# Two experts in one block of 256 rows: padding to 128 rows instead of 256 in a fused graph and expert kernel

## The chip, the cores and the metric

One core of one Trainium2 chip. The metric is the device time of one execution in microseconds; the time before is the median of three runs.

## What is computed

The reference takes `x` (32 batches of 256 tokens of 128 values) and `adj` (256x256) through four residual layers, each behind a layer norm:

```
x = x + graph0(layernorm(x))     # A_hat @ x, 128->256, batch norm, relu, 256->128, batch norm
x = x + experts0(layernorm(x))   # a second layer norm, 8 experts, the best 2 of each token
x = x + graph1(layernorm(x))     # two graph products, then LSTMs over windows of 1, 2, 3 and 4 tokens
x = x + experts1(layernorm(x))   # 8 experts, the best 2 of each token
```

An expert is `gelu(x @ W1[e] + b1[e]) @ W2[e] + b2[e]` with 128 -> 512 -> 128 values. Each of the 8192 tokens goes through its two best experts alone, so each expert layer has 16384 rows of work, sorted by expert.

## The kernel before

**Tiles and groups.** The 8192 tokens are 64 tiles of 128. For an expert layer they are cut into three groups (`GROUPS`: 8, 24 and 32 tiles in layer 0; 24, 24 and 16 in layer 1). For each group the kernel finds each token's two experts (the *prep* of the group: steps PG, PS, PL, PT, PX, PR, PC, PW of the order), gives each of its rows a slot so that the rows of one expert stand together, and scatters the rows to these slots in DRAM (step Z: 8 indirect DMAs on POOL, L661). The rows of each expert are padded up to a whole **block** of `BLK = 256`, so that a block has one expert, whatever the counts are. The number of blocks of a group is therefore the worst case, `(rows + 8 * 255) // 256`: 15, 31, 39, 31, 31 and 23, together 170. All of them are worked through in every run; `ids` tells the expert of each.

**A block** is loaded by a transposing DMA on SP (L537), and then takes three steps:

- Ua and Ub, `up(n, hp)` (L854 to L856): each makes 2 of the 4 parts of the hidden layer, with 3 f16 matmuls of 256 columns for each part (weights high x rows high, weights high x rows low, weights low x rows high). ACT follows with `gelu(n, hp)` (L1159), 2 activations of 256 columns.
- D, `down(n)` (L870): 8 fp32 matmuls of 128 columns, for 2 halves of 128 rows and 4 parts. DVE adds the bias in `result(n)` (L1604), and SP stores the block (L555).

PE, ACT and DVE each read the block's expert into a register from `ids` (`load_expert_id`, L480) and use it to address weights and biases. In a profile such register work is seen as TENSOR_LOAD, FUSED_REGOPS, ALU_OP and MOVE of the engine's sequencer (PEldq, ACTq, DVEq). In the rows of the program's order it is TENSOR_LOAD, ISA and REGISTER_ALU.

After the last block of a group POOL gathers each token's two results (step Y, L676, 8 indirect DMAs for 4 tiles), and DVE adds them to `x_tok` (step K, L1616). At most four such chunks are in flight: Y of chunk q waits for K of chunk q - 4.

**The second graph layer** runs in 8 units of 8 tiles: steps F1 to F5 (graph products), 11 LSTM steps, each GA (gate matmuls on PE, L934 to L946, tanh on ACT, L1206) and H (DVE), and T (adding the unit to `x_tok`, L1705). It is a chain: each LSTM step needs the last one.

**The order** of all this is the string `ORDER`, one letter a step, read by `step_order()`. A dot is the next step of `main_steps()` (preps and units), `x` is the next half of a block (Ua or Ub, with D of the block before it after Ub), z is Z, y is Y, k is K, v exchanges an expert's weights for those of layer 1, and s is the statistics of a unit. Every engine issues its part of each step in this one order. Blocks of layer 0 fill the time beside prep 2 and units 0 to 3, and blocks of layer 1 the time beside units 4 to 7. The last group can only be prepared after unit 7.

Of the kernel before, what the change touches and what calls it, by code (L numbers as in the profile page):

```python
# [25 lines left out]
BLK = 256  # L26
GROUPS = ((0, 0, 8), (0, 8, 32), (0, 32, 64), (1, 0, 24), (1, 24, 48), (1, 48, 64))
# [6 lines left out]
NBMAX = max(BLOCKS)  # L34
# [3 lines left out]
KMAX = GMAX * P // BLK  # L38
# [31 lines left out]
class Chain:  # L70
# [24 lines left out]
    def leave(self, count):  # L95
# [4 lines left out]
ORDER = ("............................z.....z....x..xx.xx.z.xzz.z.zxxxx......xx.xx.x.x.xxx..x..x..x.x...xx..x."  # L100
         "x.x....xxz..y.xx.xxxxxxxx.yxxxxxkxxzkxxxzxs.xx.zxz..zzx..xxxxxxxxxxxxxzx.x.xxx.x.xx..xxx.zx.xxxxxxxx"
         "x.xx.x.y...xyyxxx..yxxk..xx..xkx.xs.xx.....k.x..xx..xx..x..x..xk..x..xxx..xs.x.xx..x..xx.x.....x..xx"
         "y..xx..xk.x.xxx..xx..x..xxxy..k..xx..x..xxx.xx.x..x..xs...x.xx...x....x.x...xx.xxxz......x..xzx..xx."
         ".x.zxz.yy....vvy..k.z.vv..kz.v.s..vv..v.k...y..xx..xxx..k..xx....xy..xxx..x..x.y.xxs.yx.xx.x.k...k.x"
         "..xx..xx.y.kx.x.xxkx..xx..x..xxx..x..x..x..xx..x.x.xs..x............x...x.xzzzzxz.x.s....x..xx..xzx."
         "...xx..x..x..xxx..x....x.x.xx.x.y...y.x..xx.y.xykx..y..xxx..x..xkx..xxx..x..kx..x..xxx.xx.xx.....x.."
         ".x..x...xx.xyxxxxxxxxxxxkzxxzxkxxxxxxxzzxxxxxxyxxxxyykxxxyxxxxxxxykxxxxxxxxxxxxxxxxxxxxxkxkxxkyxxxxx"
         "xxx.ykkkyyykkk")


def main_steps():
# [67 lines left out]
def graph_moe_kernel(nc, x, adj, L0_gnn_W1, L0_gnn_b1, L0_gnn_g1, L0_gnn_be1, L0_gnn_W2, L0_gnn_b2, L0_gnn_g2,  # L179
# [10 lines left out]
    with ExitStack() as ctx:  # L190
# [3 lines left out]
        def sem(name):  # L194
            return ctx.enter_context(nc.semaphore(name))
# [6 lines left out]
        slots_out = [dram(f"slots_out{i}", (BLOCKS[i] * BLK, D)) for i in range(NI)]  # L202
# [22 lines left out]
        iota_b = sb("iota_b", [1, NBMAX])  # L225
# [159 lines left out]
        second_norm_ready = sem("second_norm_ready")  # L385
# [1395 lines left out]
```

## Time and profile before

| | |
|---|---|
| median of 3 runs | 1294.76 us (1294.17 to 1300.83) |
| the profiled execution, its own time | 1292.49 us |
| its span | 1290.7 us |
| PE matmul busy | 1053.7 us (82%) |
| DVE, ACT, POOL busy | 747.2, 703.8, 534.6 us |
| mean granted TensorE clock | 0.919 |

The span is the time from the first to the last recorded instruction. Busy time is the time in which an engine had an instruction of its own running. Matmuls overlap in the records: the pitch from one start to the next is what each really takes, and it is shorter than the duration of one.

### The profile page before, as it was taken

How to read it: one execution, taken by the hardware profiler on the slowest of the kernel's cores; microseconds unless marked ns; L12 is line 12 of the kernel's file. 1: busy time of each engine (PE TensorE's matmuls, PEld its weight loads, DVE VectorE, ACT ScalarE, POOL GpSimd, SP SyncE). 2: the span in 40 equal slices, each digit the busy share in tenths (PEclk: the TensorE clock that was granted, in tenths of full speed). 3: DMA queues.
4: the chain of work that ended last, by engine and by line, in shares of the span. 5: the costliest groups of instructions: out<-in, count | busy, mean ns of one | idle time of the engine just before them, and what ended most of it. 6: DMA issues, size and time to landing. Idle time of an engine off the chain costs nothing. (4 is left out here: it accounts for less than half of the span.)

```text
span 1290.7 us, 25066 instructions
## 1 busy us (share of the span) xinstructions
PE 1053.7 (82%) x7641; PEld 845.9 (66%) x7641; DVE 747.2 (58%) x2155; ACT 703.8 (55%) x1563; POOL 534.6 (41%) x592
## 2 busy tenths in 40 slices
PE   6889358978999799899897589898698899898940
PEld 4653346867988668678764457777566768797940
DVE  7857787645234656467846755676945467622232
ACT  3756464843566456566654456565556466544410
POOL 2400165767743730000077774000076662276555
PEclk9989558989999899999898898999799999998985
DMA  6640263343444321112225232111122234356632
GB/s 166 214 145 0 65 197 86 103 111 101 115 93 78 77 56 42 28 43 46 51 67 167 84 84 67 29 46 42 32 77 66 76 84 87 73 138 139 137 96 75
DMA packets 180120, 112.45 MB, mean 87 GB/s; under 512 B 105898, under 2 KB 162432, under 8 KB 180000
## 3 DMA queue, kind: packets, MB, share of 16 engines
q1 hardware_dynamic: 159488, 65.06, 20.5%
q0 software_dynamic: 20512, 45.84, 12.4%
q8 instruction: 68, 1.11, 0.4%
q14 instruction: 52, 0.43, 0.1%
HBM read 33.11 MB, written 55.44 MB: 69 GB/s over the span
## 5 line engine op out<-in xcount | busy, mean ns | idle before, releaser
L676 POOL DMA_INDIRECT arena<-slots_out,slot x256 | 248.6, 971 | 155.9 <-issue 97.8
L661 POOL DMA_INDIRECT slots_in<-hid,slot x208 | 204.4, 982 | 252.8 <-DVE slot L1582 189.3
L1206 ACT ACTIVATE hid<-ps,bsum 128x256 f32<-128x256 f32 (+2 forms) x312 | 155.8, 565 | 129.3 <-PE ps L946 88.2
L854 PE MATMUL ps<-hid,W1h 128*128 128x256 f16 x680 | 192.2, 283 | 16.2 <-DMA hid<-slots_in 15.2
L855 PE MATMUL ps<-hid,W1h 128*128 128x256 f16 x680 | 192.2, 283 | 0.0
L1159 ACT ACTIVATE arena<-ps,eb 128x256 f32<-128x256 f32 x340 | 136.8, 474 | 101.2 <-PE ps L856 97.5
L856 PE MATMUL ps<-hid,W1l 128*128 128x256 f16 x680 | 191.9, 282 | 0.0
L1159 ACT ACTIVATE hid<-ps,eb 128x256 f32<-128x256 f32 x340 | 136.5, 473 | 97.7 <-PE ps L856 93.6
L870 PE MATMUL ps<-W,arena 128*128 x1360 | 170.6, 280 | 9.6 <-DVE hid L1604 9.6
L1604 DVE TENSOR_TENSOR hid<-ps,eb 128x256 f32<-128x256 f32 x170 | 72.1, 424 | 182.1 <-PE ps L870 167.1
L661 POOL DMA_INDIRECT slots_in<-arena,slot x48 | 46.4, 966 | 304.6 <-DVE slot L1582 290.9
L870 PEld LDWEIGHTS ps<-W,arena 128*128 128x128 f32 x1360 | 162.5, 196 | 12.7 <-issue 11.4
L870 PE MATMUL ps<-W,hid 128*128 x1360 | 166.9, 276 | 2.6 <-ACT arena L1159 1.5
L870 PEld LDWEIGHTS ps<-W,hid 128*128 128x128 f32 x1360 | 159.4, 193 | 5.3 <-issue 4.0
L1616 DVE SCALAR_TENSOR_TENSOR x_tok<-arena,wts,x_tok 128x128 f32<-128x128 f32 x256 | 73.0, 348 | 36.0 <-DMA arena<-slots_out,slot 34.9
L854 PEld LDWEIGHTS ps<-hid,W1h 128*128 x680 | 68.8, 101 | 31.1 <-issue 19.0
L934 PE MATMUL ps<-arena,wihT 128*128 128x256 f16 (+1 forms) x208 | 61.6, 296 | 28.4 <-DVE arena L1698 14.8
L855 PEld LDWEIGHTS ps<-hid,W1h 128*128 x680 | 68.8, 101 | 14.1
L1693 DVE SCALAR_TENSOR_TENSOR hid<-hid 128x512 f32<-128x512 f32 (+2 forms) x88 | 48.2, 548 | 50.5 <-ACT hid L1216 49.7
L856 PEld LDWEIGHTS ps<-hid,W1l 128*128 x680 | 69.0, 101 | 10.2
L944 PE MATMUL ps<-hid,whhT 128*128 128x256 f16 (+2 forms) x192 | 58.8, 306 | 7.3 <-DVE hid L1695 7.0
L935 PE MATMUL ps<-arena,wihT 128*128 128x256 f16 (+1 forms) x208 | 61.6, 296 | 0.0
(251 smaller groups left out, 1863.1 us busy)
## 6 DMA issues: line engine op xcount, KB each, us to landing
slots_out<-hid SPq DMA_DIRECT2D x170, 128.0 KB
slots_in<-zero POOLq DMA_DIRECT2D x45, 256.0 KB, 6.1
arena<-in_L_ffn_W SPq DMA_DIRECT2D x16, 256.0 KB, 3.1
arena<-slots_out,slot POOLq DMA_INDIRECT x256
out<-x_tok SPq DMA_DIRECT2D x16, 256.0 KB
slots_in<-hid,slot POOLq DMA_INDIRECT x208, 2.3
hid<-slots_in SPq DMA_TRANSPOSE x170
eb<-in_L_ffn_b SPq DMA_DIRECT2D x2, 512.0 KB, 11.8
```

What stands on the lines that cost most here:

```text
L661: pool.indirect_dma_start(slots_in[b], bass.IndirectOffsetOnAxis(ap=slot[:, l, k, t:t + 1], axis=0), lnh[t // 4][:, t % 4, :], None).then_ ...
L676: pool.indirect_dma_start(ygat[:, t % (4 * RINGC), k, :], None, slots_out[inst], bass.IndirectOffsetOnAxis(ap=slot[:, l, k, t:t + 1], axis ...
L854: mm(o, wh, b[:, 0:BLK], start=True, stop=False)
L855: mm(o, wh, b[:, BLK:2 * BLK], start=False, stop=False)
L856: last = mm(o, wl, b[:, 0:BLK], start=False, stop=True)
L870: last = mm(o, hf[n % 2][:, kt * BLK + h * P:kt * BLK + (h + 1) * P], W2[:, bass.ds(e, 1), kt, :].rearrange("p a c -> p (a c)"), start=(kt ...
L934: mm(o, wi[:, 0, :], xin[:, 0], start=True, stop=False)
L935: mm(o, wi[:, 0, :], xin[:, 1], start=False, stop=False)
L1159: last = act.activation(hf[n % 2][:, ht * BLK:(ht + 1) * BLK], up_bank(n, hp)[:, (ht % 2) * BLK:(ht % 2 + 1) * BLK], ACT.Gelu, bias=eb1[:, ...
L1206: act.activation(gate[:, gt, 0:w], ps[:, gt, 0:w], ACT.Tanh, scale=(1.0 if gt == 2 else 0.5) / (SC * HSC), bias=bsum[:, (p - 1) * 4 + gt:( ...
L1604: tt(yb_out[q], down_bank(n), eb2[:, bass.ds(e, 1), :].to_broadcast([P, 2, D]), ALU.add)\
L1616: last = stt(v, ygat[:, t % (4 * RINGC), k, :], wts[:, l, k, t:t + 1], v, ALU.mult, ALU.add)
```

## The change

1. `HB = 128`: rows are padded to 128, and a block holds two halves that may belong to two experts. A group has `HALVES = (rows + 8 * 127) // 128` halves and half as many blocks, rounded up: 12, 28, 36, 28, 28 and 20, together 152. The last block of each group has one half.
2. `up`, `gelu`, `down` and `result` loop over the two halves, each with its own expert register. A block has 24 f16 matmuls of 128 columns where it had 12 of 256, 8 activations of 128 columns where it had 4 of 256, and 2 additions where it had one. The register loads are two per block on each of three engines.
3. The scale of layer 0's second norm moves ahead of the router: `stat[5]` and `stat[6]`. Splitting a chunk of tokens then takes one activation and one DVE instruction of 512 columns in place of four and four of 128; the roots of a prep get two or three small DVE instructions more ahead of `deviations_ready`.
4. `main_steps()` puts the LSTM weights' step W behind prep 1, and the zero fill of the slots waits for all 8 experts' weights in place of 3.
5. `ORDER` is another string, for 152 blocks.

```diff
+HB = BLK // 2
-BLOCKS = [((end - first) * P * TOP_K + E * (BLK - 1)) // BLK for _, first, end in GROUPS]
+HALVES = [((end - first) * P * TOP_K + E * (HB - 1)) // HB for _, first, end in GROUPS]
+BLOCKS = [-(-h // 2) for h in HALVES]
...
-ORDER = ("............................z.....z....x..xx.xx.z.xzz.z.zxxxx......xx.xx.x.x.xxx..x..x..x.x...xx..x."
+ORDER = ("..............z...........z...........x.xx..xx.xx..z..x...xx.xx..xx.xzxzx.x.xz.x....xxz...x.x..z...."
...
-    steps = [("A",)] + prep(0) + [("W",)]
-    for i in range(1, NL0):
+    steps = [("A",)] + prep(0) + prep(1) + [("W",)]
+    for i in range(2, NL0):
...
         def load_expert_id(eng, regs, n):
             inst, i = place(n)
-            eng.load(regs[n % 2], ids[0:1, inst, i:i + 1])
-        def expert_id(eng, regs, n):
-            return eng.snap(regs[n % 2], min_val=0, max_val=E - 1)
+            for h in halves(n):
+                eng.load(regs[n % 2 * 2 + h], ids[0:1, inst, 2 * i + h:2 * i + h + 1])
+        def expert_ids(eng, regs, n):
+            return [eng.snap(regs[n % 2 * 2 + h], min_val=0, max_val=E - 1) for h in halves(n)]
+        def halves(n):
+            inst, i = place(n)
+            return range(min(2, HALVES[inst] - 2 * i))
...
-            pool.wait_ge(weights_high, 3)
+            pool.wait_ge(weights_high, E)
...
-                for ht in (2 * hp, 2 * hp + 1):
-                    o = up_bank(n, hp)[:, (ht % 2) * BLK:(ht % 2 + 1) * BLK]
-                    wh = W1h[:, bass.ds(e, 1), ht, :].rearrange("p a c -> p (a c)")
-                    wl = W1l[:, bass.ds(e, 1), ht, :].rearrange("p a c -> p (a c)")
-                    mm(o, wh, b[:, 0:BLK], start=True, stop=False)
-                    mm(o, wh, b[:, BLK:2 * BLK], start=False, stop=False)
-                    last = mm(o, wl, b[:, 0:BLK], start=False, stop=True)
+                for h, e in enumerate(expert_ids(pe, regs, n)):
+                    for ht in (2 * hp, 2 * hp + 1):
+                        o = up_bank(n, hp)[:, (ht % 2) * BLK + h * HB:(ht % 2) * BLK + (h + 1) * HB]
+                        wh = W1h[:, bass.ds(e, 1), ht, :].rearrange("p a c -> p (a c)")
+                        wl = W1l[:, bass.ds(e, 1), ht, :].rearrange("p a c -> p (a c)")
+                        mm(o, wh, b[:, h * HB:(h + 1) * HB], start=True, stop=False)
+                        mm(o, wh, b[:, BLK + h * HB:BLK + (h + 1) * HB], start=False, stop=False)
+                        last = mm(o, wl, b[:, h * HB:(h + 1) * HB], start=False, stop=True)
...
-                for h in range(2):
+                for h, e in enumerate(expert_ids(pe, regs, n)):
                     o = down_bank(n)[:, h, :]
...
-                for ht in (2 * hp, 2 * hp + 1):
-                    last = act.activation(hf[n % 2][:, ht * BLK:(ht + 1) * BLK],
-                                          up_bank(n, hp)[:, (ht % 2) * BLK:(ht % 2 + 1) * BLK], ACT.Gelu,
-                                          bias=eb1[:, l, bass.ds(e * HT + ht, 1)], scale=UNSC)
+                for h, e in enumerate(expert_ids(act, regs, n)):
+                    for ht in (2 * hp, 2 * hp + 1):
+                        a = (ht % 2) * BLK + h * HB
+                        last = act.activation(hf[n % 2][:, ht * BLK + h * HB:ht * BLK + (h + 1) * HB],
+                                              up_bank(n, hp)[:, a:a + HB], ACT.Gelu,
+                                              bias=eb1[:, l, bass.ds(e * HT + ht, 1)], scale=UNSC)
...
-                if l == 0:
-                    for t in range(4):
-                        z = t0 - first + t
-                        last = act.activation(v[:, t, 0:D], x4[:, t, :], ACT.Copy, scale=stat[:, 7, z:z + 1])
-                else:
-                    last = act.activation(v[:, :, 0:D], x4, ACT.Copy, scale=SC)
+                last = act.activation(lnh[t0 // 4][:, :, 0:D], lnx[:, q % 4 * 4:q % 4 * 4 + 4, :], ACT.Copy)
...
-                tt(yb_out[q], down_bank(n), eb2[:, bass.ds(e, 1), :].to_broadcast([P, 2, D]), ALU.add)\
-                    .then_inc(result_ready, 1)
+                for h, e in enumerate(expert_ids(dve, regs, n)):
+                    last = tt(yb_out[q][:, h, :], down_bank(n)[:, h, :],
+                              eb2[:, bass.ds(e, 1), :].rearrange("p a d -> p (a d)"), ALU.add)
+                last.then_inc(result_ready, 1)
```

**PE, blocks at the end of the program, the load and the first up matmuls.** Before, with L480 the load of the expert and L854 to L856 the up matmuls of one part and the next:

```order
L480 TENSOR_LOAD ids
L483 ISA
L854 MATMUL ps<-hid,W1h 128x256
L855 MATMUL ps<-hid,W1h 128x256
L856 REGISTER_ALU
L856 MATMUL ps<-hid,W1l 128x256
L854 ISA
```

The same place in the changed kernel, where L481 is the load and L861 to L863 are the up matmuls:

```order
L481 TENSOR_LOAD ids x2
L484 ISA
L861 MATMUL ps<-hid,W1h 128x128
L862 MATMUL ps<-hid,W1h 128x128
L863 REGISTER_ALU
L863 MATMUL ps<-hid,W1l 128x128
L861 ISA
```

The load is doubled. Each group of three up matmuls has an ISA and a REGISTER_ALU as before; a block had 4 such groups of 256 columns and has 8 of 128.

**PE, from the last up matmuls into the down step of a block.** Before, with L870 the down matmuls:

```order
L856 MATMUL ps<-hid,W1l 128x256
L870 ISA
L870 MATMUL ps<-W,arena 128x128
L870 ISA
L870 MATMUL ps<-W,arena 128x128
L870 ISA
L870 MATMUL ps<-W,arena 128x128
L870 ISA
L870 MATMUL ps<-W,arena 128x128 x5
```

In the changed kernel, where L876 is the down step (the first 10 of its 16 rows):

```order
L863 MATMUL ps<-hid,W1l 128x128
L484 ISA
L876 MATMUL ps<-W,arena 128x128
L876 ISA
L876 MATMUL ps<-W,arena 128x128
L876 ISA
L876 MATMUL ps<-W,arena 128x128
L876 ISA
L876 MATMUL ps<-W,arena 128x128
L876 ISA
L876 MATMUL ps<-W,arena 128x128
```

The last four of the 8 down matmuls had no ISA of their own, and now each has one.

**POOL, the last two groups.** Before, with L661 the scatters and L676 the gathers:

```order
L676 DMA arena<-slots_out,slot 128x128 x40
L661 DMA slots_in<-hid,slot 9984x256 x48
L676 DMA arena<-slots_out,slot 128x128 x48
L661 DMA slots_in<-hid,slot 5888x256 x32
L676 DMA arena<-slots_out,slot 128x128 x80
```

In the changed kernel, where L668 scatters and L683 gathers:

```order
L683 DMA arena<-slots_out,slot 128x128 x48
L668 DMA slots_in<-hid,slot 9216x256 x48
L683 DMA arena<-slots_out,slot 128x128 x32
L668 DMA slots_in<-hid,slot 5120x256 x32
L683 DMA arena<-slots_out,slot 128x128 x96
```

Two chunks of gathers (16 DMAs) have moved from ahead of the last group's scatters (x32) to behind them.

## Rows read from the trace of the kernel before

**Rows 1.** The page: busy time by engine, and 40 slices of PE and its clock.
```profile
PE 1053.7 (82%) x7641; PEld 845.9 (66%) x7641; DVE 747.2 (58%) x2155; ACT 703.8 (55%) x1563; POOL 534.6 (41%) x592
PE   6889358978999799899897589898698899898940
PEclk9989558989999899999898898999799999998985
```

**Rows 2.** Busy by stretch: PE, PEld, DVE, ACT, POOL; PEclk, DMA share, GB/s.
```profile
269.00:442.00 173.00, 159.93 (x1285) 138.59 (x1285) 77.14 (x220) 94.11 (x222) 102.38 (x106) 0.96 0.42 98
442.00:525.00 83.00, 74.58 (x537) 58.42 (x537) 50.57 (x134) 48.72 (x106) 18.97 (x20) 0.97 0.20 49
442.00:1091.00 649.00, 562.21 (x4072) 439.00 (x4073) 403.23 (x1061) 381.51 (x826) 225.04 (x228) 0.95 0.24 63
646.00:732.00 86.00, 61.38 (x379) 42.82 (x379) 52.78 (x135) 45.45 (x93) 63.59 (x65) 0.91 0.37 113
1166.00:1239.00 73.00, 72.18 (x630) 67.79 (x629) 20.58 (x64) 36.38 (x93) 44.33 (x47) 0.97 0.61 138
```

**Rows 3.** The chain that ended last: start us, us, what.
```profile
1171.09 1.79 PE ps L870 x16
1174.18 1.79 PE ps L870 x16
...
1236.12 1.80 PE ps L870 x16
1238.05 0.43 DVE hid L1604
```

**Rows 4.** Instructions in order of time in one dense block.
```profile
1192.33 1.57 ACT L1159 ACTIVATE hid<-ps,eb 128x256 f32<-128x256 f32 x4 [1.53 <-PE ps L856]
...
1194.39 0.27 PE L854 MATMUL ps<-hid,W1h 128*128 128x256 f16 x1
1194.49 0.27 PE L855 MATMUL ps<-hid,W1h 128*128 128x256 f16 x1
```

**Rows 5.** One line's instructions, L956 in 1090:1092: count, duration ns, first and last start.
```profile
L956 PE MATMUL ps<-ident,hid x16: 219/219/219, 1090.3 to 1091.1; 128*128 128x128 f16 x16
```

**Rows 6.** PE's sequencer: L480 in all, L856 in 269.2:270.1, L870 in 1195.2:1195.75.
```profile
L480 PEldq TENSOR_LOAD <-ids x170: 295/306/1125, 186.0 to 1232.9; - x170
...
L856 PEldq ALU_OP  x4: 32/32/32, 269.3 to 270.0; - x4
...
L870 PEldq FUSED_REGOPS  x4: 46/46/46, 1195.3 to 1195.6; - x4
```

**Rows 7.** Costliest groups by form: count, busy us, mean ns, idle before.
```profile
L1206 ACT ACTIVATE hid<-ps,bsum 128x512 f32<-128x512 f32 x104 | 67.3, 687 | 44.6 <-PE ps L936 23.0 <-PE ps L946 19.6 <-DVE hid L1695 2.0
L1604 DVE TENSOR_TENSOR hid<-ps,eb 128x256 f32<-128x256 f32 x170 | 72.1, 424 | 182.1 <-PE ps L870 167.1 <-issue 10.3 <-DMA slots_out<-hid 2.9
L1206 ACT ACTIVATE hid<-ps,bsum 128x256 f32<-128x256 f32 x120 | 47.4, 474 | 40.6 <-PE ps L946 35.3 <-PE ps L936 5.1
L1137 ACT ACTIVATE hid<-hid,stat 128x128 f16<-128x128 f32 x52 | 16.8, 415 | 0.0
```

**Rows 8.** DVE in order of time at step W: the low halves of the LSTM weights.
```profile
154.38 2.48 DVE L1449 SCALAR_TENSOR_TENSOR wihT<-ps,wihT 128x512 f16<-128x512 f32 x4
...
157.82 1.29 DVE L1449 SCALAR_TENSOR_TENSOR whhT<-ps,whhT 128x512 f16<-128x512 f32 x2 [0.16 <-ACT whhT L1091]
```

**Rows 9.** PE at the first block of group 1, and all of L1705 (end of a unit).
```profile
269.28 0.39 PE L854 MATMUL ps<-hid,W1h 128*128 128x256 f16 x1 [7.44 <-DMA hid<-slots_in]
269.46 0.42 PE L855 MATMUL ps<-hid,W1h 128*128 128x256 f16 x1
...
L1705 DVE SCALAR_TENSOR_TENSOR x_tok<-ps,x_tok x16: 681/692/693, 439.3 to 1091.5; 128x512 f32<-128x512 f32 x16
```

**Rows 10.** POOL in order of time: the last group's scatters, a late gather, the tail.
```profile
1119.73 0.98 POOL L661 DMA_INDIRECT slots_in<-hid,slot  x1 [43.28 <-DVE slot L1582]
1159.05 0.95 POOL L661 DMA_INDIRECT slots_in<-hid,slot  x1 [0.30 <-issue]
1222.89 0.94 POOL L676 DMA_INDIRECT arena<-slots_out,slot  x1 [8.63 <-DVE x_tok L1616]
1243.88 1.01 POOL L676 DMA_INDIRECT arena<-slots_out,slot  x1 [11.20 <-issue]
```

**Rows 11.** The chain at the last group's first block.
```profile
1165.81 0.39 PE ps L854
```

More of the change, by code:

```diff
@@ L201, in graph_moe_kernel @@
         slots_in = [dram(f"slots_in{i}", (BUFFER_BLOCKS[i] * BLK, 2 * D), F16) for i in range(BUFFERS)]
-        slots_out = [dram(f"slots_out{i}", (BLOCKS[i] * BLK, D)) for i in range(NI)]
+        slots_out = [dram(f"slots_out{i}", (HALVES[i] * HB, D)) for i in range(NI)]
         xt = sb("x_tok", [P, NT, D])
@@ L268, in graph_moe_kernel @@
         r8 = sb("r8", [P, 4, E])
-        gtk = sb("gtk", [P, E, KMAX])
-        geb = route_raw[0:1, 4:6, :].rearrange("p k n -> p (k n)")[:, 0:NBMAX * (E - 1)]\
+        gtk = route["L"].rearrange("p t e -> p (t e)")[:, 0:E * KMAX].rearrange("p (e k) -> p e k", k=KMAX)
+        geb = route_raw[0:1, 4:6, :].rearrange("p k n -> p (k n)")[:, 0:NHMAX * (E - 1)]\
             .rearrange("p (b e) -> p b e", e=E - 1)
-        ids = sb("ids", [1, NI, NBMAX], I32)
+        ids = sb("ids", [1, NI, NHMAX], I32)
         slot = sb("slot", [P, 2, TOP_K, NT], I32)
@@ L469, in expert_registers @@
         def expert_registers(eng, who):
-            return [eng.alloc_register(f"{who}_expert{q}") for q in range(2)]
+            return [eng.alloc_register(f"{who}_expert{q}") for q in range(4)]
         def place(n):
@@ L1120, in split_tokens @@
                 t0 = 4 * (q - l * NCH)
-                if t0 == first:
-                    if l == 0:
-                        act.wait_ge(second_norm_ready, inst + 1)
-                    else:
-                        for i, (_, a, b) in enumerate(GROUPS[0:NL0]):
-                            if a < end and b > first:
-                                act.wait_ge(scattered[i], 16 * (b - a) * TOP_K)
+                if t0 == first and l > 0:
+                    for i, (_, a, b) in enumerate(GROUPS[0:NL0]):
+                        if a < end and b > first:
+                            act.wait_ge(scattered[i], 16 * (b - a) * TOP_K)
                 act.wait_ge(tokens_turned, q + 1)
@@ L1502, in split_tokens @@
                 dve.wait_ge(router_high, q + 1)
[L1503 removed]
+                tt(lxT[q % 2][:, 4 * P:8 * P], bank(q % 2), lxT[q % 2][:, 0:4 * P], ALU.subtract)\
                     .then_inc(router_low, 1)
                 dve.wait_ge(tokens_high, q + 1)
[L1506 to L1515 removed]
+                v = lnh[t0 // 4]
+                last = tt(v[:, :, D:2 * D], lnx[:, q % 4 * 4:q % 4 * 4 + 4, :], v[:, :, 0:D], ALU.subtract)
                 last.then_inc(tokens_low, 1)
```

76 lines of the change are left out of this document (32 added, 44 removed).

## The prediction

> **What bounds the kernel now.** The page shows PE busy for 82% of the span, with three weak places: the start of layer 0, single slices in the units, and the last 50 us [rows 1]. I read three stretches. From the first block of group 1 at 269.3 to the end of unit 0 at about 440 [rows 9] PE is busy for 160 of 173 us at a clock of 0.96 [rows 2]. From there to the end of unit 7 at 1091.5 [rows 9] it is busy for 562 of 649 us, and the chain of LSTM steps sets the time: unit 1 had about 9.5 blocks beside it in 83 us, unit 3 only 3.5 in 86 us [rows 2] (block counts here are counted off `ORDER`). A block there is nearly free. In the last stretch PE does nothing but blocks, one in every 3.09 us [rows 3].
>
> Such a block is 12 up matmuls at a pitch of 0.109 us (1194.39 to 1194.49 and on [rows 4]), 1.30 us, and a down step of 1.79 us [rows 3]. Together 3.09, with PE busy for 72.2 of 73 us [rows 2]: the array itself is the bound. Behind the last block come 32 gathers, from 1243.88 on [rows 10], which the change leaves as they are.
>
> **The change, part by part.** 152 blocks in place of 170 are 18 less, and six of the 152 are half empty. If the array alone counted and a block's price stayed, 21 blocks of 3.09 us would be 65 us. Two things stand against that: the price of a block, and where the blocks stand.
>
> *The price on the array.* 24 matmuls of 128 columns. Nearest row: the 16 f16 matmuls of 128x128 of L956, each with other weights, start within 0.8 us for 15 pitches [rows 5], 0.055 us each. So 24 x 0.055 = 1.3 us, as before. The Trainium skill says otherwise ("TensorE: Matmul & The Clock Gate", Back-to-back issue gap): a stream of pairs of weight load and matmul at N = 128 sustains about 81 ns a matmul. By that rule, an estimate, the up step is 24 x 0.081 = 1.9 us and the block 3.7. The row of L956 speaks against it, in a run of only 16.
>
> *The price on PE's sequencer.* Each group of three up matmuls carries an ISA and a REGISTER_ALU. When the array had just been idle, the ALU_OPs of the first four groups started at 269.3 and 270.0 [rows 6]: 0.7 us for three groups, 0.23 each. Before, a group is 0.327 us of array (3 x 0.109), so this was hidden. Now it is 0.165 us of array (3 x 0.055), and the sequencer is slower than the array. In the down step the four FUSED_REGOPS of L870 span 0.37 us, 0.3 on the row [rows 6]: about 0.12 a matmul, against 1.79 / 8 = 0.22 of array. A register load is 0.306 us [rows 6], and there are two. Sum of a block on the sequencer: 2 x 0.31 + about 0.1 of registers + 8 x 0.23 + 8 x 0.12 + about 0.1 of waits = 3.6 to 3.7 us. Before: 0.4 + 4 x 0.23 + 4 x 0.12 + 0.3 = 2.1, under 3.09. I take 3.7. A block in a dense row then costs 0.6 us more than before. Ends: 0 more (if loads and registers overlap more than these rows show), 0.9 more (loads of 0.45; the longest one took 1.125).
>
> Beside the LSTM, gate matmuls of 256 to 512 columns stand ahead of most blocks. They need little of the sequencer and much of the array, so it gets ahead and the 0.6 us is mostly hidden there.
>
> *ACT and DVE.* Four gelus take 1.57 us with the last one's 0.47, a pitch of 0.36 [rows 4]. From 512 to 256 columns one tanh loses 687 - 474 = 213 ns [rows 7], so 128 columns less are about 0.107 and the pitch is 0.25: a block's gelus go from 1.45 to 2.0 us, +0.55. DVE's addition of 424 ns [rows 7] becomes two, about +0.1, and each of the two engines' sequencers has one more load, about 0.3. All of it lies far below 3.7 us in the dense stretches. If everything were on the LSTM chain it would be 1.25 us a block.
>
> *Start to the first block of group 1.* Step W's DVE work of 4.7 us [rows 8] goes behind prep 1. In the split of a chunk, four activations at a pitch of 0.3 become one of 512 columns, about 0.5 to 0.6 us less [rows 7], in 2 + 6 chunks. But the order now puts one block and one down step more ahead of prep 1's counts, on an array that runs there at half clock (a pitch of 0.21 us [rows 9]), some 6 us, and the roots have 0.6 us more. I book 0; ends -8 and +3. Later zero fill: 0, it is done long before the scatters either way.
>
> *Group 1 to the end of unit 0.* 37 blocks, as 37.5 before. Some 26 of them stand in rows of blocks without LSTM steps: 26 x 0.6 = +15.6, less half a block and 2 us that prep 2 saves in its splits: **+12**. Ends 0 and +22.
>
> *Units 1 to 7 with preps 3 and 4.* 69 blocks where there were 77. Eight blocks less at the small price of a block there (0.5 us; ends 0 and 3.1, which is 25 us): -4. Against it a share of 69 x 1.25 = 86 us. ACT is busy for 382 and DVE for 403 of these 649 us [rows 2], and most loads fall into waits; I take a tenth, +8. Net **+4**, ends -20 and +40. Larger `ids` and `gtk` tables in three preps: **+1**.
>
> *The last group.* Its scatters start at 1119.73, the last at 1159.05 [rows 10], its first block at 1165.81 [rows 11]: 47 us from the slots on, set by POOL, which the change leaves. Then 23 blocks in 71 us. Now 19.5 blocks at 3.7 are 72: +1. The gathers of the group before come next: two chunks (20 us) have moved behind the scatters, and the last chunk waits for a K that stands behind block 148, so it ends 2 us after the last block. **+2**. Here even a free dispatch gains little: 32 scatters and 64 gathers at 1.27 us (31 pitches in 39.3 us) are 122 us from the slots on, against 124 before (1119.73 to 1243.88 [rows 10]).
>
> **Sum.** 12 + 4 + 1 + 2 = +19 on the profiled execution's 1292.5: 1311.5. It stands 2.3 us under the median, so **1314 us**, 1.5% slower.
>
> **Rivals.**
>
> - *The dispatch is hidden* (the sequencer's loads and registers overlap): group 1 to unit 0 gives -3, the units -4 to -20, the end -3. That is 10 to 26 us less, 1280. For it: PE's sequencer ran up to a microsecond ahead before. Against it: the pitch of 0.23 us was measured when nothing held it back. This is the case on the faster side; it decides when a block costs the sequencer under 3.15 us.
> - *The chain of the LSTM takes the cost.* Gelus on ACT, and loads on ACT and DVE, stand in the same queue as the tanh of a step. If half of the 86 us lies on the chain, the units give +39, and the whole 1349. For it: ACT and DVE alternate step by step with no slack of their own. Against it: unit 1 with 9.5 blocks is no longer than unit 3.
> - *The array needs 0.6 us more a block* (a matmul of 128 columns at 0.08 us where weights and rows alternate). Then nothing hides it in the units either: 69 x 0.6 = 41, less 8 x 3.1 = 25: +16 in place of -4, so 1334. The skill's rule above is this case.
>
> That fewer blocks run is certain: the count is fixed when the program is built.
>
> **How the numbers follow.** Forecast 0.50, dispatch hidden 0.25, chain 0.15, array 0.10. A measurement can tell 0.5% here, 6.5 us. Within the forecast's own bounds (-8 to +3, 0 to +22, -20 to +40) I give 0.03 to faster, 0.09 to the same; of the hidden case 0.19 is faster and 0.06 the same. So 0.22 faster, 0.15 the same, 0.63 slower. The range 1272 to 1345 takes in most of the hidden case and the array case and leaves out the full chain case.
>
> **What would show it.** Right: in the last stretch one block in 3.6 to 3.8 us, with pairs of up matmuls at 0.055 inside a group of three and gaps between groups; the end of unit 0 about 12 us later; units within 3 us of before. The hidden case shows 3.1 to 3.2 a block. The array case shows 3.7 with an even pitch of 0.08 and no gaps. The chain case shows units of 85 to 92 us with PE idle and the tanh of L1203 waiting behind gelus. I would be wrong altogether if the first block of group 1 moved by over 10 us, since everything behind it moves along.

## The result, and the profile after

The changed kernel takes **1331.2 us** (median of 4 runs, 1331.0 to 1334.7) where the kernel before, beside it on the same chip, takes 1296.6: a ratio of **1.030, 95% interval 1.027 to 1.033**. A second set of runs gave 1333.0 us and 1.033 (1.030 to 1.036). The forecast was 1314 us, 1.5% slower. The direction held, and PE's sequencer did become the limit; the size of the loss is twice the forecast.

The page of the changed kernel: against [rows 1] PE has 9 us more of matmul time, and the span is 38 us longer, so PE's share fell from 82% to 80%. ACT has 50 us more.

```profile
PE 1062.9 (80%) x8841; PEld 836.7 (63%) x8841; DVE 748.1 (56%) x2247; ACT 754.1 (57%) x2027; POOL 534.2 (40%) x586
PE   6986368699999899888776687988897898979920
PEclk9988578799999999999997889998898899989965
```

The chain that ended last, in the last group (start us, us, what). The down steps follow each other every 3.99 us (median of the pitches from 1201.43 to 1265.40), where before it is 3.10 by the same measure ([rows 3] shows one pitch of 3.09). From 1229.38 to 1265.40 are nine pitches in 36.0 us, 4.0 each. The last lines are the tail of the program: the result of the last block but two, the eight additions behind it, and then the gathers of the chunk that waited for them.

```profile
1229.38 2.05 PE ps L876 x16
1232.32 0.23 PE ps L861
1233.47 2.05 PE ps L876 x16
1236.36 0.17 PE ps L861
1237.44 2.05 PE ps L876 x16
...
1265.40 2.06 PE ps L876 x16
1267.83 0.28 DVE hid L1600
1268.11 1.06 DVE x_tok L1613 x4
...
1269.98 0.36 DVE x_tok L1613
1270.41 0.70 issue
1271.11 0.94 POOL arena L683
```

One group of three up matmuls and the start of the next, in order of time. Inside the group the pitch is 0.06 us, but the next group starts 0.11 us after the third matmul: one group in every 0.23 to 0.25 us. In [rows 4] the pitch is even, 0.10 to 0.11. ACT's row holds the eight gelus of a block.

```profile
1232.32 0.23 PE L861 MATMUL ps<-hid,W1h 128*128 128x128 f16 x1
1232.38 2.31 ACT L1156 ACTIVATE arena<-ps,eb 128x128 f32<-128x128 f32 x8 [1.72 <-PE ps L863]
1232.38 0.22 PE L862 MATMUL ps<-hid,W1h 128*128 128x128 f16 x1
1232.44 0.22 PE L863 MATMUL ps<-hid,W1l 128*128 128x128 f16 x1
...
1232.55 0.23 PE L861 MATMUL ps<-hid,W1h 128*128 128x128 f16 x1
...
1232.80 0.23 PE L861 MATMUL ps<-hid,W1h 128*128 128x128 f16 x1
```

What PE's sequencer did for one block there, line by line (count, duration ns, first and last start): four groups of up matmuls in 1231.1:1232.0, the down step in 1233.2:1234.3, the two loads in 1234.3:1235.0, and in 1231.0:1235.3 the four instructions that fetch an id for use.

```profile
L863 PEldq ALU_OP  x4: 32/32/32, 1231.2 to 1231.9; - x4
L876 PEldq FUSED_REGOPS  x7: 46/46/46, 1233.5 to 1234.2; - x7
L481 PEldq TENSOR_LOAD <-ids x2: 300/301/302, 1234.4 to 1234.8; - x2
L484 PEldq FUSED_REGOPS  x4: 65/65/80, 1231.0 to 1235.1; - x4
```

From one block's first L484 at 1231.0 to the next block's at 1235.1 is the whole block, 4.07 us. Of it (starts read to the nanosecond in the trace): the two loads 0.72 (one starts 0.36 after the other, although each lasts 0.30), the two rows of four up groups 0.85 and 0.88, the down step to the first load 1.05, and what lies between these parts (the last matmul of a row, and waits) 0.28, 0.18 and 0.11.

The windows that answer to [rows 2] (PE, PEld, DVE, ACT, POOL; clock, DMA share, GB/s): group 1 to the end of unit 0, units 1 to 7, unit 1 with its blocks, and the last group.

```profile
264.00:456.00 192.00, 179.02 (x1707) 149.50 (x1708) 78.41 (x249) 113.23 (x360) 112.40 (x116) 0.97 0.40 91
456.00:1115.00 659.00, 557.24 (x4635) 435.71 (x4633) 405.40 (x1112) 411.10 (x1062) 204.65 (x205) 0.94 0.22 56
458.00:541.00 83.00, 77.22 (x697) 62.77 (x697) 52.05 (x148) 58.56 (x159) 10.42 (x12) 1.00 0.19 46
...
1200.00:1273.00 73.00, 70.64 (x709) 59.77 (x707) 18.08 (x71) 38.80 (x141) 44.95 (x48) 1.00 0.49 118
```

The rows that mark the ends of these stretches: the first blocks of group 1 and of the last group (each had waited for its slots), the units' ends, the first scatter of the last group, and a gather that waited for K.

```profile
264.12 0.28 PE L861 MATMUL ps<-hid,W1h 128*128 128x128 f16 x1 [6.34 <-DMA hid<-slots_in]
...
1192.38 0.29 PE L861 MATMUL ps<-hid,W1h 128*128 128x128 f16 x1 [6.93 <-DMA hid<-slots_in]
```

```profile
L1702 DVE SCALAR_TENSOR_TENSOR x_tok<-ps,x_tok x16: 678/680/692, 456.0 to 1116.1; 128x512 f32<-128x512 f32 x16
```

```profile
1146.05 0.99 POOL L668 DMA_INDIRECT slots_in<-hid,slot  x1 [80.13 <-DVE slot L1578]
...
1247.02 0.95 POOL L683 DMA_INDIRECT arena<-slots_out,slot  x1 [10.08 <-DVE x_tok L1613]
...
1271.11 0.94 POOL L683 DMA_INDIRECT arena<-slots_out,slot  x1 [4.25 <-DVE x_tok L1613]
```

From such rows of each trace the span is cut into stretches. A unit ends with the pair of L1702, of which the first counts. "Tail" is from the last block's result to the first gather of the last four chunks.

| us | to group 1's first block | from there to end of unit 0 | units 1 to 7 | to last scatters | to its first block | its blocks | tail | last 32 gathers | span |
|---|---|---|---|---|---|---|---|---|---|
| before | 269.3 | 170.0 | 651.7 | 28.8 | 46.1 | 75.1 | 3.0 | 46.8 | 1290.7 |
| changed | 264.1 | 191.9 | 659.4 | 30.6 | 46.3 | 80.3 | 8.5 | 47.9 | 1329.0 |
| difference | -5.2 | +21.9 | +7.8 | +1.8 | +0.2 | +5.2 | +5.5 | +1.1 | +38.3 |
| forecast | 0 | +12 | +4 | +1 | last four and this one together +2 | | | | +19 |

So 22 us of the 38 were lost in the stretch where PE is busy for 93% (179.0 of 192), 12 in the last group, and 8 in the seven units.

### The profile page after: what moved, and what is told of

Its sections match the earlier page's. It is cut to its first block, busy times and chain, and to the rows that moved or that the text cites. A ratio compares the mean times of both kernels' runs of the same rounds, so it can differ in the third digit from the quotient of the medians.

```text
span 1329.0 us, 30137 instructions
## 1 busy us (share of the span) xinstructions
PE 1062.9 (80%) x8841; PEld 836.7 (63%) x8841; DVE 748.1 (56%) x2247; ACT 754.1 (57%) x2027; POOL 534.2 (40%) x586
## 4 chain that ended last, share of the span: by engine, by line
PE 50%; DVE 22%; POOL 10%; ACT 8%; issue 7%; DMA 2%; DVEq 0%; ACTq 0%; POOLq 0%
PE ps L876 13%; POOL slots_in L668 7%; PE ps L861 5%; ACT hid L1203 4%; PE ps L863 3%; PE ps L862 3%; PE ps L887 3%; PE ps L940 3%; POOL arena L683 3%; PE ps L942 3%; PE ps L941 2%; PE ps L773 2%; PE ps L738 2%; DVE hid L1692 2%; PE ps L912 2%
## 5 line engine op out<-in xcount | busy, mean ns | idle before, releaser
L668 POOL DMA_INDIRECT slots_in<-hid,slot x208 | 205.6, 988 | 287.0 <-DVE slot L1578 223.4
L683 POOL DMA_INDIRECT arena<-slots_out,slot x256 | 249.1, 973 | 155.2 <-issue 90.8
L861 PE MATMUL ps<-hid,W1h 128*128 128x128 f16 x1192 | 243.5, 227 | 22.9 <-DMA hid<-slots_in 13.3
L862 PE MATMUL ps<-hid,W1h 128*128 128x128 f16 x1192 | 240.0, 224 | 0.0
L863 PE MATMUL ps<-hid,W1l 128*128 128x128 f16 x1192 | 240.0, 223 | 0.0
L1156 ACT ACTIVATE arena<-ps,eb 128x128 f32<-128x128 f32 x608 | 169.7, 378 | 116.3 <-PE ps L863 109.6
L1156 ACT ACTIVATE hid<-ps,eb 128x128 f32<-128x128 f32 x584 | 164.1, 381 | 86.4 <-PE ps L863 75.1
L1600 DVE TENSOR_TENSOR hid<-ps,eb 128x128 f32<-128x128 f32 x298 | 73.1, 286 | 221.1 <-PE ps L876 197.6
L876 PE MATMUL ps<-W,hid 128*128 x1168 | 153.7, 286 | 9.4 <-DVE hid L1600 8.3
L876 PE MATMUL ps<-W,arena 128*128 x1216 | 155.2, 281 | 1.9 <-DVE hid L1600 0.8
L668 POOL DMA_INDIRECT slots_in<-arena,slot x48 | 47.4, 988 | 270.8 <-DVE slot L1578 257.1
L861 PEld LDWEIGHTS ps<-hid,W1h 128*128 x1192 | 118.0, 99 | 59.4 <-issue 27.7
L876 PEld LDWEIGHTS ps<-W,hid 128*128 128x128 f32 x1168 | 141.3, 197 | 15.3 <-issue 15.1
L876 PEld LDWEIGHTS ps<-W,arena 128*128 128x128 f32 x1216 | 143.0, 193 | 7.6 <-issue 7.5
L862 PEld LDWEIGHTS ps<-hid,W1h 128*128 x1192 | 119.7, 100 | 6.3
L863 PEld LDWEIGHTS ps<-hid,W1l 128*128 x1192 | 118.6, 99 | 2.7
```

What stands on the lines that cost most here:

```text
L668: pool.indirect_dma_start(slots_in[b], bass.IndirectOffsetOnAxis(ap=slot[:, l, k, t:t + 1], axis=0), lnh[t // 4][:, t % 4, :], None).then_ ...
L683: pool.indirect_dma_start(ygat[:, t % (4 * RINGC), k, :], None, slots_out[inst], bass.IndirectOffsetOnAxis(ap=slot[:, l, k, t:t + 1], axis ...
L861: mm(o, wh, b[:, h * HB:(h + 1) * HB], start=True, stop=False)
L862: mm(o, wh, b[:, BLK + h * HB:BLK + (h + 1) * HB], start=False, stop=False)
L863: last = mm(o, wl, b[:, h * HB:(h + 1) * HB], start=False, stop=True)
L876: last = mm(o, hf[n % 2][:, kt * BLK + h * P:kt * BLK + (h + 1) * P], W2[:, bass.ds(e, 1), kt, :].rearrange("p a c -> p (a c)"), start=(kt ...
```

## The experiments

Ratios are to the kernel before, on the same chip. "Dense" is the time of a block in a row of blocks of the last group; before it is 3.10 and in the changed kernel 3.99. The stretches come from one execution of each kernel, which can lie some us beside its median: that of after_again took 1325.5 us, that of a_static_act_dve 1314.5 and that of b_128_columns 1309.2.

| kernel | median us | ratio, 95% | dense | group 1 to unit 0 | units 1 to 7 | its blocks | tail |
|---|---|---|---|---|---|---|---|
| a_whole | 1285.6 | 0.994 (0.992 to 0.997) | 3.10 | 173.2 | 647.6 | 64.7 | 10.6 |
| a_one_load | 1294.1 | 1.001 (0.998 to 1.004) | 3.18 | 173.2 | 659.6 | 66.4 | 9.6 |
| a_static_pe | 1295.6 | 0.999 (0.997 to 1.002) | 3.18 | 178.4 | 656.3 | 65.8 | 10.4 |
| a_stale | 1315.4 | 1.018 (1.014 to 1.021) | 3.59 | 183.3 | 661.5 | 73.4 | 8.5 |
| a_static_act_dve | 1318.8 | 1.020 (1.015 to 1.024) | 3.98 | 188.3 | 649.0 | 79.9 | 8.8 |
| a_act_whole | 1326.3 | 1.027 (1.024 to 1.030) | 3.99 | 190.4 | 657.5 | 80.3 | 8.5 |
| a_k_early | 1330.6 | 1.025 (1.021 to 1.029) | 4.00 | 192.0 | 665.3 | 80.7 | 3.6 |
| after_again | 1333.0 | 1.033 (1.030 to 1.036) | 3.99 | 192.1 | 656.8 | 80.3 | 8.5 |
| b_split | 1358.4 | 1.047 (1.043 to 1.050) | 3.99 | 188.7 | 662.5 | 94.4 | 3.8 |
| b_128_columns | 1302.9 | 1.005 (1.003 to 1.007) | 3.18 | 175.7 | 657.3 | 77.1 | 3.0 |
| b_stat | 1290.6 | 0.994 (0.993 to 0.996) | 3.10 | 169.8 | 652.3 | 75.0 | 3.7 |
| b_stat_w | 1284.5 | 0.994 (0.992 to 0.996) | 3.10 | 171.4 | 652.0 | 75.1 | 3.4 |

A name with a_ is the changed kernel with an edit, one with b_ the kernel before with an edit. b_stat_w's smaller time belongs to its chip, where the kernel before takes 1293.3; its ratio is that of b_stat.

**Is it PE's sequencer?** a_static_pe takes all register work off PE:

```diff
-                        load_expert_id(pe, regs, n)
-                for h, e in enumerate(expert_ids(pe, regs, n)):
+                for h, e in ((h, 0) for h in halves(n)):
```

> The changed kernel, but PE reads no expert: up and down use expert 0's weights for every half, with fixed addresses, so PE has no register load, ISA or REGISTER_ALU in a block. The results of the experts are those of expert 0. Matmuls, ACT and DVE stay as they are. Dispatch theory (PE's sequencer sets 4.0 us a block): a dense block falls to 3.1 to 3.2 us, unit 0 ends near 430 instead of 456, and the whole is about 1290 us against 1331. Array theory (24 matmuls of 128 columns cost the array 0.6 to 0.9 us more): a dense block stays at 3.7 to 4.0 and the whole at 1325 to 1331. Chain theory (ACT and DVE beside the LSTM): units stay as long as now, the dense block may fall.

The array alone needs 3.18 us for the block of 24 narrow matmuls, and the whole loss is gone (ratio 0.999). a_one_load keeps the registers, but both halves share them on all three engines:

```diff
-            for h in halves(n):
-                eng.load(regs[n % 2 * 2 + h], ids[0:1, inst, 2 * i + h:2 * i + h + 1])
+            eng.load(regs[n % 2 * 2], ids[0:1, inst, 2 * i:2 * i + 1])
...
-            return [eng.snap(regs[n % 2 * 2 + h], min_val=0, max_val=E - 1) for h in halves(n)]
+            e = eng.snap(regs[n % 2 * 2], min_val=0, max_val=E - 1)
+            return [e for h in halves(n)]
```

> The changed kernel, but both halves of a block use the expert of the first, so rows of the second half may go through a wrong expert. PE, ACT and DVE read one id a block, and the addresses of the first half serve the second. There are still 24 matmuls of 128 columns, 8 gelus and 2 additions. Dispatch theory: PE's sequencer needs about 2.6 us a block, less than the array's 3.1, so a dense block is 3.1 to 3.2 us and the whole about 1290 us. Array theory: 3.7 a block and about 1325 us.

Again 3.18 us and a ratio of 1.001. The shared id takes away more than a load: in the last group's blocks (1187.35 to 1206.43, six of them) PE's sequencer has 23 ALU_OPs for the up matmuls, where the changed kernel has 48 in six blocks.

```profile
L863 PEldq ALU_OP  x23: 32/32/32, 1187.8 to 1206.2; - x23
```

So it is neither the 24 matmuls nor register addressing as such, but the second id with all that hangs on it, loads and addresses. a_static_act_dve does to ACT and DVE what the first one did to PE:

```diff
-                for h, e in enumerate(expert_ids(act, regs, n)):
+                for h, e in ((h, 0) for h in halves(n)):
...
-                for h, e in enumerate(expert_ids(dve, regs, n)):
+                for h, e in ((h, 0) for h in halves(n)):
```

> The changed kernel, but ACT and DVE read no expert (bias of expert 0 for every half); PE as changed. Dispatch theory: a dense block stays at 4.0 us, and the whole falls by 0 to 8 us, what loads on ACT and DVE cost the LSTM steps. Chain theory: units get shorter by 3 us or more each, and the whole falls by 20 us or more.

The dense block stays at 3.98, so ACT and DVE have no part in it. The units took 649.0, where the changed kernel has 659.4 and 656.8 in its two profiles, 8 to 10 us more, and group 1 to unit 0 took 188.3, where it has 191.9 and 192.1. How much of this is ACT's and DVE's work is taken up below.

**How much of the price is the load?** a_stale leaves out one TENSOR_LOAD of PE a block and keeps both sets of addresses (PE alone passes `one`):

```diff
-            for h in halves(n):
+            for h in (range(1) if one and n >= 2 else halves(n)):
```

> The changed kernel, in which PE loads only the first half's expert of a block; the register of the second half keeps the id that block 0 or 1 left in it, so the second halves are worked with a wrong expert on PE (ACT and DVE as before). All addresses of the two halves stay apart: 8 groups of three up matmuls and 8 down matmuls, each with its own register instructions. It takes away one TENSOR_LOAD of PE a block and nothing else. Theory (PE's sequencer sets a dense block, every instruction of it adds): dense block 3.97 - 0.36 = 3.61 us; over the 57 or so dense blocks outside the units about 18 us less than the changed kernel, 1311 us. Rival (only the spread of addresses counts, the load lies under waits): 3.9 to 4.0 us a block, 1327 to 1331. Rival 2 (two loads close behind each other are the dear part): under 3.4 us a block, below 1302.

The chain of a_stale in the last group:

```profile
1212.13 2.05 PE ps L876 x16
1215.80 2.05 PE ps L876 x16
1219.38 2.05 PE ps L876 x16
1223.02 2.05 PE ps L876 x16
1226.63 2.05 PE ps L876 x16
```

14.50 us for four blocks, 3.63 (median over the stretch 3.59, against 3.61 expected and 3.99 before the edit). The gain against the changed kernel on the same chip is 17.6 us: 8.8 from group 1 to unit 0 and 6.9 in the last group's blocks. The load is 0.40 of the 0.89 us. What is left above the array's 3.18, 0.41 us, goes with the second set of addresses (its whole price may be higher, as a_one_load cannot go below the array).

**Is it the array?** b_128_columns cuts each up matmul of the kernel before in two, and leaves its registers alone:

```diff
-                    mm(o, wh, b[:, 0:BLK], start=True, stop=False)
-                    mm(o, wh, b[:, BLK:2 * BLK], start=False, stop=False)
-                    last = mm(o, wl, b[:, 0:BLK], start=False, stop=True)
+                    for h in (0, P):
+                        mm(o[:, h:h + P], wh, b[:, h:h + P], start=True, stop=False)
+                        mm(o[:, h:h + P], wh, b[:, BLK + h:BLK + h + P], start=False, stop=False)
+                        last = mm(o[:, h:h + P], wl, b[:, h:h + P], start=False, stop=True)
```

> The kernel before with each up matmul of 256 columns cut into two of 128, with the same weights' address, so there are 24 up matmuls a block but no more register loads, ISA or REGISTER_ALU rows than before. Nothing else changes. Dispatch theory: PE's sequencer has 12 plain matmuls more and stays under 3.1 us a block, so a dense block is 3.1 to 3.2 us and the whole within 0.5% of before (1295 to 1302). Array theory (a pair of weight load and matmul of 128 columns sustains about 0.08 us): 3.7 us a block, 1335 us or more.

Its chain, a block in every 3.18 us:

```profile
1214.74 1.84 PE ps L871 x16
1217.92 1.84 PE ps L871 x16
1221.10 1.84 PE ps L871 x16
```

The array pays 0.08 us for the block, 24 matmuls at 0.058 in place of 12 at 0.109 ((1.30 + 0.085) / 24). The rival of the array is refuted in its size.

**The split by itself** is b_split: the kernel before, its order and its 170 blocks, worked in halves with two ids that are the same:

```diff
-            eng.load(regs[n % 2], ids[0:1, inst, i:i + 1])
+            for h in range(2):
+                eng.load(regs[n % 2 * 2 + h], ids[0:1, inst, i:i + 1])
```

with `up`, `gelu`, `down` and `result` as in the change.

> The kernel before with its order, its 170 blocks and its padding to 256, but each block's two halves are computed as in the change: two registers a block on PE, ACT and DVE (both read the same id), 24 matmuls of 128 columns, 8 gelus, 2 additions, 16 ISA and 16 REGISTER_ALU-like rows more on PE. Dispatch theory: a dense block costs 3.97 us here too, the last group's 23 blocks take 91 us in place of 71 (+20), group 1 to unit 0 gets 16 to 20 us longer, the units 8 to 12 us: about 1345 to 1355 us. If the loss came with the new order or the finer padding instead, it would stay at 1297 to 1305.

62 us slower: this is the price without the saving. The last group's 23 blocks alone lose 19.3 us, 0.84 each. Another 12.7 us went ahead of them: from the first scatter to the first block are 58.8 us where it was 46.1, with PE busy for 52.4 of them on the blocks of the group before.

**The saving by itself** is a_whole: the changed kernel with its 152 blocks and its order, each block worked whole as before, with the first half's expert (`up`, `gelu`, `down` and `result` as in the kernel before):

```diff
-            for h in halves(n):
-                eng.load(regs[n % 2 * 2 + h], ids[0:1, inst, 2 * i + h:2 * i + h + 1])
+            eng.load(regs[n % 2 * 2], ids[0:1, inst, 2 * i:2 * i + 1])
```

> The order and the 152 blocks of the changed kernel, but a block is computed as before: one expert (that of its first half), 12 matmuls of 256 columns, 4 gelus, one addition. Rows of the second half may go through a wrong expert. It shows what fewer blocks in this order are worth at the old price. Dispatch theory: a dense block is 3.1 us again, units are no longer than before, the last group is bound by POOL, and the whole is 1275 to 1288 us. If the order of the changed kernel itself were the loss, it would stay above 1297.

The ratio is 0.994, and b_stat, which has none of the padding change, has the same 0.994. **18 blocks less, at 3.10 us of array each, are worth nothing in this order that these runs can tell from part 3 alone.** Another order for 152 whole blocks was not tried. The table and the traces show where they went. Four ran before group 1's first block (11 results there in place of 15); that stretch got 9 us shorter, but b_stat_w, with all of its blocks, gets 7.9 of them. Another four are gone between unit 7 and the last group's first block, where POOL's scatters set the time (45.6 us where it was 46.1). Group 1 to unit 0 has as many blocks as before (36 or 37 results in either trace), since the order packs them there, and takes 3 us longer. Units 1 to 7 have 68 in place of 76 and gain 4.1 us: 0.5 each. In the last group three blocks less gain 10.4 us, and then the tail takes 7.6 of them back: 32 scatters and 64 gathers have to go through POOL, and the last chunk's K stands behind a block near the end. From the first scatter to the first of the last 32 gathers are 120.9 us where it was 124.2.

**Parts 3 and 4 of the change.** b_stat is the kernel before with part 3 alone; b_stat_w adds part 4.

```diff
-                stt(z(1), z(0), -1.0, prstd[:, 0, 0:nt], ALU.mult, ALU.mult).then_inc(deviations_ready, 1)
+                stt(z(1), z(0), -1.0, z(5), ALU.mult, ALU.mult).then_inc(deviations_ready, 1)
...
-                    for t in range(4):
-                        z = t0 - first + t
-                        last = act.activation(v[:, t, 0:D], x4[:, t, :], ACT.Copy, scale=stat[:, 7, z:z + 1])
+                last = act.activation(lnh[t0 // 4][:, :, 0:D], lnx[:, q % 4 * 4:q % 4 * 4 + 4, :], ACT.Copy)
```

> The kernel before with part 3 of the change alone: the scale of the second norm ahead of the router, and one instruction of 512 columns for four of 128 in the splits of layer 0. Prep 0 and 1 get shorter: the first scatter of group 1 moves from 203.1 to about 199, so does the first block of group 1 (269.3 to 265), and all behind it moves along: 1290 to 1294 us, 2 to 6 less than before. If those preps are not on the path, no change.

```diff
-    steps = [("A",)] + prep(0) + [("W",)]
-    for i in range(1, NL0):
+    steps = [("A",)] + prep(0) + prep(1) + [("W",)]
+    for i in range(2, NL0):
...
-            pool.wait_ge(weights_high, 3)
+            pool.wait_ge(weights_high, E)
```

> The kernel before with parts 3 and 4 of the change: the scale of the second norm ahead of the router, step W behind prep 1, the zero fill of the slots behind all 8 experts' weights. Blocks, padding and the order string are those of before. Part 3 alone gave 1290.6 us (ratio 0.994). Theory (W's DVE work delayed prep 1 by its 4.7 us): first block of group 1 some 3 to 5 us earlier than with part 3 alone, at about 263 to 265 in place of 267.5; of this 1 to 4 us reach the end, 1287 to 1290. Rival (the order string, written for W's old place, makes W's matmuls and copies late for the groups behind it, or DVE had slack there): no change against part 3 alone, 1290 to 1292.

Group 1's first block in b_stat_w, 6.1 us earlier than b_stat's 267.5 and 7.9 earlier than in [rows 9]:

```profile
261.37 0.39 PE L853 MATMUL ps<-hid,W1h 128*128 128x256 f16 x1 [4.01 <-DMA hid<-slots_in]
```

Its profile is 5 us shorter than b_stat's, but the two ran on different chips and the ratios are equal, so whether part 4 adds anything stays open. Both are faster than either kernel of the case, by 0.6%, with intervals that leave out 1.

**The tail.** a_k_early moves four letters k of `ORDER` (the additions of chunks 20 to 23) to places ahead of blocks 133, 137, 141 and 144.

```diff
-          "xzxxxzxzzxkxxyyxxxxxxkxyxxxxxxxxxxxxxxyyyxyxxxxkxxxxkxxxxxxyxxkxxyy.kyykkkkkkk")
```

(The last piece of the string, in which they stood.)

> The changed kernel with four marks of its order moved: the additions K of chunks 20 to 23 stand ahead of blocks 133, 137, 141 and 144 instead of 135 to 151. In the changed kernel the gathers of chunks 25 and 27 waited for K21 and K23, and the last group's first gather started 8.4 us behind its last result (1281.1 against 1272.7). Both theories: that gap falls to about 3 us, and the whole by 4 to 6 us, to about 1326. If POOL was not what held the tail, no change.

The tail shrinks from 8.5 to 3.6 us, so its cause is shown. The whole did not come out clearly faster: its profile lost 5.8 us in units 1 to 7, which the moved steps don't touch (PE's clock was lower there, see below), and its interval (1.021 to 1.029) overlaps the changed kernel's in one set (1.027 to 1.033), though not in the other (1.030 to 1.036). A gain of the tail's 5 us is neither shown nor excluded.

**What made the units longer?** a_act_whole gives ACT back its one load and four gelus of 256 columns, for both halves the first half's bias:

```diff
-                for h, e in enumerate(expert_ids(act, regs, n)):
-                    for ht in (2 * hp, 2 * hp + 1):
-                        a = (ht % 2) * BLK + h * HB
+                e = act.snap(regs[n % 2 * 2], min_val=0, max_val=E - 1)
+                width = HB * len(halves(n))
+                for ht in (2 * hp, 2 * hp + 1):
+                        a = (ht % 2) * BLK
```

> The changed kernel with ACT as in the kernel before: one register load a block and 4 gelus of 256 columns, both halves with the first half's bias (a wrong bias for the second half). PE and DVE as in the changed kernel. The dense block should stay at 3.97 us either way. Theory (register work and gelus on ACT lengthened units 1 to 7): end of unit 0 to end of unit 7 at 650 to 653 us in place of 659.5, the whole 1321 to 1325. Rival (it is DVE's loads, or PE, or variation between profiles): 656 to 661 us there, the whole 1328 to 1332.

> The changed kernel itself once more, for the spread of its profile's stretches: the same within 0.3%, 1328 to 1335 us; end of unit 0 to end of unit 7 within 2 us of 659.5 if the stretches of one profile can be compared at that size, else up to 5 us apart.

The units took 657.5 us; the changed kernel again 656.8. That is the rival's band, so neither the number of gelus nor ACT's second load by itself shows there. The repeat also shows what a single profile can tell: 2.7 us between two profiles of one kernel here, 0.2 us from group 1 to unit 0, nothing in the last group's blocks.

**The clock in the units.** TensorE's clock has two levels, 1.2 and 2.4 GHz, and the mean granted clock of a stretch tells how long it ran at the lower one. Units 1 to 7 in a_static_act_dve and in a_k_early (PE, PEld, DVE, ACT, POOL; clock, DMA share, GB/s):

```profile
451.00:1100.00 649.00, 549.24 (x4643) 429.70 (x4641) 400.62 (x1113) 407.76 (x1066) 206.35 (x206) 0.95 0.22 57
455.00:1120.30 665.30, 565.51 (x4644) 440.29 (x4642) 405.62 (x1113) 410.84 (x1064) 205.52 (x205) 0.92 0.22 56
```

By the clock records of the traces, units 1 to 7 have this much time at the lower level, beside the length of the stretch:

| kernel | us at 1.2 GHz | units 1 to 7 |
|---|---|---|
| before | 62.6 | 651.7 |
| a_static_act_dve | 64.9 | 649.0 |
| after_again | 78.5 | 656.8 |
| a_act_whole | 78.5 | 657.5 |
| a_whole | 78.5 | 647.6 |
| changed | 81.9 | 659.4 |
| a_one_load | 92.2 | 659.6 |
| a_stale | 95.6 | 661.5 |
| a_k_early | 102.4 | 665.3 |

At half the clock the array's work takes twice as long. In the changed kernel's last group PE starts after 6.93 us without work at a granted clock of 0.50, and a matmul of 128 columns starts every 0.107 us; four microseconds on, at 1.00, one starts every 0.055 (the windows, and matmuls in each):

```profile
1192.30:1196.20 3.90, 3.69 (x34) 3.36 (x35) 0.00 (x0) 1.58 (x7) 2.98 (x4) 0.50 0.44 103
1196.20:1200.00 3.80, 3.78 (x42) 3.31 (x41) 0.34 (x2) 2.67 (x11) 2.89 (x4) 1.00 0.58 123
```

```profile
1193.63 0.31 PE L861 MATMUL ps<-hid,W1h 128*128 128x128 f16 x1
1193.74 0.31 PE L862 MATMUL ps<-hid,W1h 128*128 128x128 f16 x1
...
1196.26 0.22 PE L862 MATMUL ps<-hid,W1h 128*128 128x128 f16 x1
1196.31 0.22 PE L863 MATMUL ps<-hid,W1l 128*128 128x128 f16 x1
```

So, as an estimate, 14 to 17 us less at the lower level can shorten the stretch by up to 7 to 8.5 us. That is most of the 8 to 10 us that a_static_act_dve gains, and 20.5 us more can explain all that a_k_early loses. Whether ACT's and DVE's register work costs the time itself, or the pauses that it makes on PE lower the clock, or the clock differs by chance, these runs don't tell. It is not the clock that parts a_whole from the changed kernel there: 78.5 us against 78.5 and 81.9, and yet 9 to 12 us less.

## Why the prediction was right or wrong

**Held.** *The array is not the limit*: a pitch of 0.055 forecast from [rows 5], 0.06 in a group and 0.058 in b_128_columns. The Trainium skill's figure of about 81 ns a matmul for a stream of N = 128 ("TensorE: Matmul & The Clock Gate", Back-to-back issue gap) is not what this kernel shows. *PE's sequencer becomes the limit*: gaps between groups of three, gone in a_static_pe. *ACT's gelus*: 2.31 us for eight, with the last one's 0.38, so 1.93 for seven pitches and a pause; forecast 2.0 for eight. *The last group starts 47 us behind its first scatter, by POOL*: 46.3. *Blocks in the units are nearly free*: -4 forecast for eight less, -4.1 in a_whole, one profile each. Of the rivals, a hidden dispatch would have been 3.1 to 3.2 us a block, and a chain that takes half of the cost 39 us more in the units.

**Right by luck.** *Loads and narrow gelus cost the units +8.* The size is near the 9 to 12 us between a_whole and the two profiles of the changed kernel, but it was a tenth taken of 86 us without a row for it, and what it was added up from is not borne out: four gelus in place of eight gave nothing that shows (a_act_whole, 657.5), and neither did one load on each engine in place of two (a_one_load, 659.6). b_128_columns, with ACT and DVE untouched, has 657.3 against 651.7, with 77.3 us at the lower clock against 62.6: the clock alone moves this stretch by as much as the term.

**The step that failed first is the sum of a block on PE's sequencer**, 3.6 to 3.7 us; it is 3.99. One row was read as a duration where a pitch was wanted: the load's 0.306 [rows 6] is how long one lasts, and the next starts 0.36 after it: 0.72 for two in place of 0.62. The Trainium skill says that the record of a sequencer's instruction holds its execution only, with a tail behind it that is not in the profile ("Perfetto Trace Analysis", Sequencer-only Instruction); the pitch of 0.36 us beside 0.30 recorded agrees. In the block of 4.07 us above, eight groups at 0.237 are 1.89 in place of 1.84 (+0.05), the loads +0.10, the down step 1.05 in place of 0.96 (+0.09), and the rest, 0.41 us of fetching ids and waits (4.07 - 1.89 - 0.72 - 1.05), stood at 0.2 (+0.21), which had no row behind it and is the largest of the four. The upper end I gave, 0.9 more than before, is what was measured (0.89).

**Group 1 to the end of unit 0, +12: measured +21.9.** By a_whole the order and the block count make +3.2 of it, where the forecast had -3.5 (half a block less, shorter splits): 6.7 us. The splits gave 0.2 us there, not 2 (b_stat, 169.8); what else in the new order costs time there is not shown. The price makes 18.7 (191.9 - 173.2) where 15.6 stood: 3 us. It would be 26 x 0.89 = 23.1 with the forecast's count of dense blocks.

**The last group, +2: measured +12.0.** 19.5 blocks were put at 72 us, one more than 23 blocks before at 71; they took 80.3, and those before 75.1: +5.2. 19.5 x 3.99 = 77.8, and most of the rest is the first block, whose groups of three came every 0.32 us at a granted clock of 0.50, after PE had stood still for 6.93 us (1192.38 above). Then the tail: the forecast let the last chunk's gathers end 2 us behind the last block, from a K behind block 148. The K stands behind the result of block 149, the last half block follows 5 us later, and additions and issue take 3.3 us (1267.83 to 1271.11) before ten us of gathers: 8.5, where it was 3.0. And the bound of 122 us for POOL was for a queue that never waits; it waited 10.08 us at 1247.02 and 4.25 at 1271.11.

**Start, 0: measured -5.2**, within its ends. b_stat_w alone is at -7.9, so parts 3 and 4 do more than I gave them, and the extra block and down step ahead of prep 1's counts cost less than the 6 us.

The misses are -5.2, +9.9, +3.8, +0.8 and +10, together the 19 us between the forecast and the measured 38. The price of a block makes some 7 of them (3 from group 1 to unit 0, 4 in the last group's blocks), the order from group 1 to unit 0 almost 7, the tail 4 to 5.

**Open.** What makes the 8 to 10 us in the units that a_static_act_dve gives back: the register work of ACT and DVE, or the 14 to 17 us more at the lower clock. Also what makes the 9 to 12 us between a_whole and the changed kernel there, at about the same clock. Two profiles of one kernel differ by 2.7 us there, too much to go on with. A single load of a packed pair of ids was not tried; a_one_load bounds what it could give, no better than the kernel before.

## What to carry to other kernels

Finer padding saves array time only where the array sets the end; before splitting a tile, count what each piece costs the issuing engine's sequencer (loads of indices, dynamic addresses, waits) and compare that sum with the array time of the piece. Here 3.99 against 3.18 us turned 11% fewer blocks into 3% more time. Take pitches for that sum, not durations, from a stretch where the queue is dense. And make the two controls that undo each other first: the saving without its price (a_whole) showed in one run that in this order the saving itself was worth nothing that could be told from part 3.

## What the runs showed of the hardware

- A TENSOR_LOAD into a register of PE lasts 0.30 us and holds PE's sequencer for 0.36; taking one out of each block gave 0.40 a block (3.99 to 3.59).
- A group of three f16 matmuls of 128 columns with one dynamic address each for weights costs the sequencer 0.237 us (ALU_OPs from 1231.186 to 1231.896 for three) and the array 0.17; an fp32 down matmul with its own address 0.124 (1233.488 to 1234.233 for six pitches).
- 24 matmuls of 128 columns in place of 12 of 256 cost the array 0.08 us a block, and this kernel 0.3 to 0.7% of its time.
- A matmul of 128 columns starts every 0.055 us at a granted clock of 1.00 and every 0.107 at 0.50 (the last group's first block, after 6.93 us without work).
